# Loading the first of three weight blocks one step ahead in a layer kernel's first stage

## The chip, the cores and the metric

The kernel runs on one core of a Trainium2 chip. The metric is the device time of one execution in microseconds (us). One execution of the kernel before was also recorded by the hardware profiler; all times of single instructions are from that record and count from the start of its span.

## The reference

Four sequences of 1024 rows with 256 features go through two layers. Cut to what matters:

```python
x = x + tanh(g_xattn[0]) * attention(layernorm(x), ctx, ctx, mask)          # 77 keys
x = x + tanh(g_ffn[0])   * moe(layernorm(x))      # 8 experts, best 2 of a row, and a shared one
x = x + tanh(g_xattn[1]) * column_attention(layernorm(x), ctx, ctx)         # softmax over queries
x = x + tanh(g_ffn[1])   * gated_ffn(layernorm(x), int weights)             # 768 hidden
```

An expert is `h = silu(x @ w1.T + b1) * (x @ w3.T + b3); h @ w2.T + b2`, with 256 features throughout.

## The kernel before

The kernel has a first stage (attention and shared expert of layer 0, routing, and the setting out of rows by expert), a second stage (71 tiles of 128 rows through their experts), and a third (layer 1). The change is in the first.

**The first stage** goes over 8 groups of 512 rows (`NG = 8`, four tiles of 128 rows each). Group 0 is begun ahead; then step g = 1 to 7 does the attention and normalization of group g and, beside it, the shared expert and the routing of group f = g - 1. Every engine has its own list of instructions in program order, and semaphores join the lists. An engine that waits holds up all that stands behind it on its list; that goes for SyncE's list too, which issues nearly all plain DMAs.

**Expert weights.** In passing, step g also prepares the weights of expert g (step 1 those of experts 0 and 1). An expert has three blocks of 256 KB, c = 0, 1 (w1 and w3) and c = 2 (w2). A block is loaded into the buffer `stage{c}`, of which there is one for each c (`load_expert`, L314, semaphore `stage_in{c}`); ScalarE rounds it to its high part (`expert_high`, through the copy of L704, semaphore `high_done{c}`); VectorE subtracts that and keeps the low part (`expert_low`, L1793, semaphore `low_done{c}`), after which the buffer is free. The load of block (e, c) therefore waits for `low_done{c}` to reach e + 2, the low part of expert e - 1. Where these stand on the lists:

- ScalarE, step g > 1: `expert_high(g, 0)` early, behind two `silu` of the shared expert; then the logits' copy, `silu`, the copies of `n1T`, `ln2_apply` (the normalized rows `n2`, L722, which also wait for the scatter from the same buffer two groups before), `expert_high(g, 1)`, the Exp table and `route_exp`, `t2_copy` (`n2Th`), the softmax, and `expert_high(g, 2)`. In step 1 the three blocks of expert 0 stand where block 0 usually does, and `expert_high(1, 0)` directly before `expert_high(1, 1)`. In step 6 ScalarE also waits, before block 0, for `l1_out`: four copies to DRAM of setup results that lie in the room of that expert's weights.
- VectorE, step g: `residual1(g)` (the attention's residual into `x1`, L1869, which waits for the store of that buffer's last contents, `mid_out`), statistics, routing, `expert_low(g, 0)` in mid-step, `t2_low` (`n2Tl`), `shared_out(f)` (the shared expert's sum, L1894), `ln1_stats(g + 2)`, `route_c`, then `expert_low(g, 1)` and `(g, 2)`. In step 1 the three blocks of expert 0 stand in mid-step, and `expert_low(1, 0)` at the end behind `route_c`, before the other two.
- GpSimd: `rstd_second`, four scatters of the routed rows, `rstd_first(g + 2)`, which waits for `ln1_stats`, four more scatters (L536).
- SyncE, step g: `store_late(g - 1)` (two stores of 256 KB, L327, waiting for `n2Tl`; `t2_copy` later waits for them), `load_expert(g)`, `load_x(g + 2)` (512 KB, L307, waiting for `residual1`), `store_mid(g - 1)` (512 KB, L319, waiting for `shared_out`). Before step 1 stand `load_x(2)`, `load_expert(0)` and six loads of layer-1 weights (`small`, L301, semaphore `l1_in`, for which TensorE waits in `keys` at the end of step 1 and VectorE in step 2). Behind steps 2 to 5 stands a store of zeros, behind step 5 the four `l1_out` copies.

Of the kernel before, what the change touches and what calls it, by code (L numbers as in the profile page):

```python
# [14 lines left out]
NG = T // (P * GT)  # L15
# [22 lines left out]
def flamingo_kernel(nc, i, out):  # L38
    ctx = ExitStack()
    with ctx:  # L40
        sems = {}

        def sem(name):
            if name not in sems:
                sems[name] = ctx.enter_context(nc.semaphore(name))
            return sems[name]
# [203 lines left out]
        def rows(t, g, n=GT):  # L250

            return t[bass.ds(g * (GT * P), n * P), :].rearrange("(p j) d -> p j d", p=P)
# [18 lines left out]
        def above_zero(n):  # L271

            return not isinstance(n, int) or n > 0
# [25 lines left out]
        def _(sp):  # L299
# [3 lines left out]
            def load_x(g, p):  # L303

                if above_zero(GT * (g - 1)):
                    sp.wait_ge(sem("x1_done"), GT * (g - 1))
                sp.dma_start(xin[p], rows(i["x"], g)).then_inc(sem(f"x_in{p}"), 16)  # L307

            def load_expert(e):
                for c in range(3):  # L310

                    sp.wait_ge(sem(f"low_done{c}"), e + 2)
                    src = i["wexp"][bass.ds(e * (3 * P) + c * P, P), :]
                    sp.dma_start(stage[c], src).then_inc(sem(f"stage_in{c}"), 16)  # L314

            def store_mid(f, p):
                sp.wait_ge(sem("x1_done"), GT * (f + 1))
                sp.wait_ge(sem("shared_done"), pairs(f + 1))
                sp.dma_start(rows(xmid, f), x1[p]).then_inc(sem(f"mid_out{p}"), 16)  # L319

            def store_late(f):
                sp.wait_ge(sem("n2Tl_done"), KD * (f + 1))
                half = slice(now(f) * P, GT * P)
                here = slice(f % GB * (GT - now(f)) * P, (f % GB + 1) * (GT - now(f)) * P)
                for q, part in enumerate((n2Th, n2Tl)):
                    dst = late_rows[f // GB, q].rearrange("p (k n) -> p k n", k=KD)[:, :, here]
                    sp.dma_start(dst, part[:, :, half].bitcast(F32)).then_inc(sem("n2T_out"), 16)  # L327
# [26 lines left out]
            def step(g, p, load=True, store=True):  # L354
                if store and g - 1 < HALVED:
                    store_late(g - 1)
                load_expert(g)
                if load:
                    load_x(g + 2, p)
                if store:  # L360
                    store_mid(g - 1, 1 - p)

            load_x(2, 0)
            load_expert(0)
            for dst, src in ((wk.rearrange("p k j -> p (k j)"), "wk"), (wv.rearrange("p k j -> p (k j)"), "wv"),
                             (wqT, "wqT"), (wo.rearrange("p k j -> p (k j)"), "wo"), (bqk, "bqk"), (bvr, "bv")):
                small(dst, i[src], "l1_in")
            step(1, 1)

            sp.wait_ge(sem("filled"), 3)  # L370
            small(vo0[96:97, :, :], i["bo"].unsqueeze(1).broadcast_to([1, B, D]), "bo_in")
            for g in range(2, NG):
                step(g, g % 2, load=(g + 2 < NG))
                if g < 6:
                    spare = xs[SPARE + (g - 2) * 2 * P:SPARE + (g - 1) * 2 * P, :].rearrange("(a p) d -> p a d", p=P)
                    small(spare, zeros.unsqueeze(1).broadcast_to([P, 2, D]), "spare_out")
                if g == 5:
                    sp.wait_ge(sem("setup_copied"), 7)
                    sp.wait_ge(sem("bo_in"), 16)
                    small(kq_kept, kq0.rearrange("p k b s -> p (k b s)"), "l1_out")  # L380
                    small(kb_kept[0:64], kb0[0:64], "l1_out")
                    small(kb_kept[64:KV], kb0[64:KV], "l1_out")
                    small(vo_kept, vo0.rearrange("p b d -> p (b d)"), "l1_out")
# [2109 lines left out]
```

## Time and profile before

| | us |
|---|---|
| median of 3 runs | 645.39 |
| lowest and highest | 642.05, 647.87 |
| the profiled execution | 644.71 |
| its span, first to last instruction | 643.0 |

The mean granted TensorE clock of the span was 0.984 of full speed. TensorE was busy for 93% of the span, VectorE 69%, ScalarE 57%, GpSimd 39%. The first stage takes the first quarter of the span or a little more. A busy share is an average over stages, so what a change in one stage is worth has to be read from that stage's waits and from the chain of work that ended last: the profile follows that chain back from the last instruction, at each step to whatever released it.

### The profile page before, as it was taken

Reading aid. Unit: us, or ns where it says so; the run is one execution under the profiler, and the core shown is the slowest. Engines: PE = TensorE matmul, PEld = TensorE weight load, DVE = VectorE, ACT = ScalarE, POOL = GpSimd, SP = SyncE. Lnnn points to the kernel's source line nnn. Section 1 sums busy time; section 2 is a strip of 40 time slices with the busy share of each in tenths; the row PEclk is TensorE's granted clock in tenths of the full one; section 3 lists DMA queues with packets and bytes.
Section 4 is the critical chain, followed back from the end, with each engine's and each line's share of the span. In section 5 each row is a group of like instructions: output and inputs, shape, how many; then the busy total and the mean of one; then the engine's idle time right before and its main releaser. Section 6 shows DMA issues by size and latency. Waiting matters only on the chain.

```text
span 643.0 us, 12725 instructions
## 1 busy us (share of the span) xinstructions
PE 597.0 (93%) x3562; PEld 494.3 (77%) x3562; DVE 443.5 (69%) x1321; ACT 363.9 (57%) x806; POOL 248.2 (39%) x315
## 2 busy tenths in 40 slices
PE   7899999888977999999999999699899799999997
PEld 6667787765756888888888888586768677877886
DVE  5988887775744666666666663567888678867654
ACT  6687778863623455555555553155665574674633
POOL 4445465444450445322323236577424730410100
PEclk9899999998998999999999999899999989999999
DMA  7444665443265933333333317632101510100000
GB/s 204 142 153 167 206 229 175 156 166 131 87 250 179 310 109 102 108 108 100 107 109 101 106 59 265 216 113 74 42 17 62 172 63 33 67 1 33 34 34 34
DMA packets 46658, 77.53 MB, mean 121 GB/s; under 512 B 7604, under 2 KB 31615, under 8 KB 46335
## 3 DMA queue, kind: packets, MB, share of 16 engines
q1 hardware_dynamic: 38521, 57.55, 26.9%
q0 software_dynamic: 7344, 19.14, 9.0%
q8 instruction: 33, 0.54, 0.3%
q14 instruction: 34, 0.28, 0.1%
q10 hardware_dynamic: 726, 0.02, 0.1%
HBM read 44.52 MB, written 32.17 MB: 119 GB/s over the span
## 4 chain that ended last, share of the span: by engine, by line
PE 60%; DVE 13%; issue 8%; ACT 7%; DMA 4%; POOL 4%; another core or an unknown queue 3%; SPq 0%; ACTq 0%; POOLq 0%; DVEq 0%
PE bank L1660 12%; PE bank L1211 11%; PE bank L1213 11%; PE bank L1212 10%; DMA rows_by_expert<-n,pos 3%; PE bank L1681 3%; PE bank L1682 2%; PE bank L1513 2%; PE bank L1504 2%; POOL rows_by_expert L536 2%; PE bank L1629 2%; DVE xa L2142 1%; DVE st L1769 1%; DVE st L2151 1%
## 5 line engine op out<-in xcount | busy, mean ns | idle before, releaser
L582 POOL TENSOR_TENSOR yg<-yg,b 128x256 f32<-128x256 f32 x71 | 52.3, 737 | 116.0 <-ACT yg L704 116.0
L2101 DVE TENSOR_TENSOR hb<-bank,b 128x512 f32<-128x512 f32 x71 | 49.1, 692 | 59.4 <-PE bank L1213 59.1
L536 POOL DMA_INDIRECT rows_by_expert<-n,pos x64 | 65.2, 1019 | 56.9 <-DVE pos L1953 40.4
L1660 PE MATMUL bank<-n4Th,wint 128*128 128x512 f32 x192 | 75.7, 415 | 6.0 <-issue 3.8
L624 POOL DMA_INDIRECT yr<-expert_out,out_row x64 | 65.9, 1029 | 20.6 <-issue 17.4
L704 ACT ACTIVATE hTh<-bank 128x256 fp32r<-128x256 f32 x71 | 27.2, 383 | 82.0 <-PE bank L1513 82.0
L1660 PE MATMUL bank<-n4Tl,wint 128*128 128x512 f32 x192 | 72.9, 400 | 0.0
L1211 PE MATMUL bank<-w13h,xTh 128*128 x142 | 56.4, 397 | 0.2 <-DVE xTl L2108 0.2
L1213 PE MATMUL bank<-w13h,xTl 128*128 x142 | 56.0, 394 | 0.0
L1212 PE MATMUL bank<-w13l,xTh 128*128 x142 | 55.8, 393 | 0.0
L2223 DVE TENSOR_TENSOR sl<-bank,sl 128x512 f32<-128x512 f32 x48 | 33.1, 690 | 29.1 <-ACT sl L1013 28.6
L704 ACT ACTIVATE g3h<-sl 128x512 fp32r<-128x512 f32 x60 | 37.7, 628 | 25.9 <-DVE sl L2223 14.3
L1211 PE MATMUL bank<-n2Th,wsh 128*128 128x256 f32 (+1 forms) x128 | 42.7, 334 | 8.3 <-DVE n2Tl L1882 3.3
L1681 PE MATMUL bank<-wint,g3h 128*128 128x256 f32 x192 | 47.8, 290 | 0.6 <-DVE g3l L2228 0.6
L1660 PEld LDWEIGHTS bank<-n4Th,wint 128*128 128x128 f32 x192 | 36.1, 191 | 15.7 <-issue 4.2
L1013 ACT ACTIVATE sl<-bank 128x512 f32<-128x512 f32 x48 | 28.3, 590 | 34.9 <-PE bank L1660 30.5
L1211 PE MATMUL bank<-w2h,hTh 128*128 x142 | 45.8, 323 | 0.3 <-DVE hTl L2105 0.3
L1682 PE MATMUL bank<-wint,g3l 128*128 128x256 f32 x192 | 46.0, 281 | 0.0
L633 POOL TENSOR_SCALAR ve<-mv 128x4 f32<-128x4 f32 x16 | 5.8, 361 | 98.4 <-DVE mv L2155 98.3
L1660 PEld LDWEIGHTS bank<-n4Tl,wint 128*128 128x128 f32 x192 | 36.7, 191 | 8.3
L1212 PE MATMUL bank<-n2Tl,wsh 128*128 128x256 f32 (+1 forms) x128 | 40.4, 316 | 0.0
L1213 PE MATMUL bank<-n2Th,wsl 128*128 128x256 f32 (+1 forms) x128 | 40.3, 315 | 0.0
(299 smaller groups left out, 1783.8 us busy)
## 6 DMA issues: line engine op xcount, KB each, us to landing
xg<-rows_by_expert SPq DMA_DIRECT2D x71, 128.0 KB, 2.1
expert_out<-yg SPq DMA_DIRECT2D x71, 128.0 KB, 1.7
stage<-in_wexp SPq DMA_DIRECT2D x24, 256.0 KB
x_shared<-x SPq DMA_DIRECT2D x8, 512.0 KB
xa<-x_shared SPq DMA_DIRECT2D x4, 1024.0 KB
out<-ost SPq DMA_DIRECT2D x8, 512.0 KB, 2.6
xin<-in_x SPq DMA_DIRECT2D x7, 512.0 KB, 3.5
wint<-in_wint POOLq DMA_DIRECT2D x3, 768.0 KB, 10.9
```

The source lines that it names most:

```text
L536: pool.indirect_dma_start(out=xs, out_offset=bass.IndirectOffsetOnAxis(ap=pos[p][:, k, j:j + 1], axis=0), in_=n2[p][:, j, :], in_offset=No ...
L582: pool.tensor_tensor(yg[s], yg[s], b2[:, bass.ds(e, 1), :].rearrange("p a d -> p (a d)"), ALU.add)\
L624: pool.indirect_dma_start(out=yr[:, c, k, j, :], out_offset=None, in_=ys, in_offset=bass.IndirectOffsetOnAxis(ap=out_row[:, b * GB + c, k, ...
L704: return act.activation(dst, src, ACT.Copy)
L1211: mm(o, ah, bh, start=first, stop=False)
L1212: mm(o, ah, bl, start=False, stop=False)
L1213: return mm(o, al, bh, start=False, stop=final)
L1660: last = mm(bank[:, 2 * (m % 2) + w, :], wt[:, k, m * P:(m + 1) * P], part[c][:, k, :], start=(q == 0 and k == 0), stop=(q == 1 and k == K ...
L1681: mm(bank[:, j, 0:D], g3h[:, k, t], wdv[:, k, :], start=(k == 0), stop=False)
L1682: last = mm(bank[:, j, 0:D], g3l[:, k, t], wdv[:, k, :], start=False, stop=(k == ML - 1))
L2101: tt(hb[p], bank[:, p, :], b13[:, bass.ds(e, 1), :].rearrange("p a n -> p (a n)"), ALU.add)\
L2223: tt(sl3[n % 3], bank[:, 2 * (m % 2) + 1, :], sl3[n % 3], ALU.mult).then_inc(sem("g3_done"), 1)
```

## The change

`load_expert` takes the blocks it is to load. In step g SyncE's list now has blocks 1 and 2 of expert g, then `load_x`, then block 0 of expert g + 1, then `store_mid`. Ahead of the steps, the whole of expert 0 and block 0 of expert 1 are loaded, before the six `l1_in` loads. Buffers, waits and the other engines' lists stay as they are; a block 0 still waits for `low_done0` of the expert before it.

```diff
-            def load_expert(e):
-                for c in range(3):
+            def load_expert(e, parts):
+                for c in parts:
 
                     sp.wait_ge(sem(f"low_done{c}"), e + 2)
                     src = i["wexp"][bass.ds(e * (3 * P) + c * P, P), :]
...
                 if store and g - 1 < HALVED:
                     store_late(g - 1)
-                load_expert(g)
+                load_expert(g, (1, 2))
                 if load:
                     load_x(g + 2, p)
+                if g + 1 < NG:
+                    load_expert(g + 1, (0,))
                 if store:
                     store_mid(g - 1, 1 - p)
 
             load_x(2, 0)
-            load_expert(0)
+            load_expert(0, (0, 1, 2))
+            load_expert(1, (0,))
             for dst, src in ((wk.rearrange("p k j -> p (k j)"), "wk"), (wv.rearrange("p k j -> p (k j)"), "wv"),
                              (wqT, "wqT"), (wo.rearrange("p k j -> p (k j)"), "wo"), (bqk, "bqk"), (bvr, "bv")):
                 small(dst, i[src], "l1_in")
```

## Rows read from the trace of the kernel before

**Rows 1.** Waits of ScalarE to 240 us: who for whom, total us, times, longest.

```profile
ACT w13h L704 <- DMA stage<-in_wexp: 9.1, 6, 4.2
```

**Rows 2.** The chain of waits in steps 1 and 2: start us, us, what.

```profile
37.62 2.56 DMA stage<-in_wexp
...
40.21 0.64 ACT w13h L704
...
43.10 0.49 ACT n2Th L704
...
53.12 3.81 DMA rows_by_expert<-n,pos
```

**Rows 3.** Waits of ScalarE from 60 to 128 us, steps 3 to 5.

```profile
ACT w13h L704 <- DMA stage<-in_wexp: 4.4, 3, 1.6
...
ACT n L722 <- DMA rows_by_expert<-n,pos: 1.3, 3, 0.6
```

**Rows 4.** Timeline of ScalarE in step 6; in brackets the idle time before.

```profile
133.93 0.63 ACT L704 ACTIVATE w13h<-stage 128x512 fp32r<-128x512 f32 x1 [4.20 <-DMA stage<-in_wexp]
...
137.60 1.07 ACT L722 ACTIVATE n<-x,nb,rstd 128x256 f32<-128x256 f32 x2
```

**Rows 5.** Timeline of SyncE's DMA issues, steps 1, 2, 4 and 6.

```profile
22.99 1.11 SPq L301 DMA_DIRECT2D wk<-in_wk  x1
...
26.03 0.42 SPq L301 DMA_DIRECT2D bvr<-in_bv  x1
28.20 0.58 SPq L327 DMA_DIRECT2D late_rows<-n2Th  x1
28.82 0.62 SPq L327 DMA_DIRECT2D late_rows<-n2Tl  x1
37.62 1.53 SPq L314 DMA_DIRECT2D stage<-in_wexp  x3
...
45.65 0.33 SPq L319 DMA_DIRECT2D x_shared<-x  x1
...
48.73 1.53 SPq L314 DMA_DIRECT2D stage<-in_wexp  x3
...
87.59 1.96 SPq L314 DMA_DIRECT2D stage<-in_wexp  x3
...
128.22 0.34 SPq L301 DMA_DIRECT2D vo_kept<-vo  x1
```

**Rows 6.** Timeline of VectorE in steps 1, 2, 3 and 6.

```profile
43.61 1.29 DVE L1882 TENSOR_TENSOR n2Tl<-bank,n2Th 128x512 fp32r<-128x512 f32 x2 [2.29 <-ACT n2Th L704]
...
48.02 1.29 DVE L1793 TENSOR_TENSOR w13l<-stage,w13h 128x512 fp32r<-128x512 f32 x2
...
50.56 1.65 DVE L1869 SCALAR_TENSOR_TENSOR x<-bank,pscale,xin 128x256 f32<-128x256 f32 x4
...
77.07 0.69 DVE L1793 TENSOR_TENSOR w13l<-stage,w13h 128x512 fp32r<-128x512 f32 x1
...
135.54 0.19 DVE L1899 TENSOR_TENSOR logit<-bank,gbias 128x32 f32<-128x32 f32 x1 [1.90 <-PE bank L1284]
```

**Rows 7.** The page's DMA issues: KB each, median us from issue to landing.

```profile
out<-ost SPq DMA_DIRECT2D x8, 512.0 KB, 2.6
```

**Rows 8.** Stretches: us, busy us of each engine, granted clock, DMA share, GB/s.

```profile
core 0: us, PE busy (x) PEld busy (x) DVE busy (x) ACT busy (x) POOL busy (x), PEclk, DMA share, GB/s
20.00:21.00 1.00, 0.00 (x0) 0.00 (x0) 0.97 (x5) 0.00 (x0) 0.90 (x2) 1.00 1.01 371
22.00:25.00 3.00, 3.00 (x16) 3.00 (x16) 2.83 (x9) 2.35 (x10) 0.87 (x3) 0.50 0.52 169
50.50:57.00 6.50, 6.50 (x47) 5.25 (x46) 6.43 (x37) 3.86 (x9) 4.26 (x5) 1.00 0.73 260
66.00:72.00 6.00, 5.23 (x34) 4.18 (x33) 5.01 (x20) 4.41 (x10) 4.43 (x5) 1.00 0.98 330
...
77.00:81.00 4.00, 4.00 (x30) 2.74 (x29) 2.92 (x14) 3.93 (x8) 0.99 (x1) 1.00 0.01 4
```

**Rows 9.** Timeline of GpSimd in step 6: the last scatter.

```profile
132.34 0.96 POOL L536 DMA_INDIRECT rows_by_expert<-n,pos  x1 [0.30 <-issue]
```

## The prediction

> **What bounds the kernel now.** The change touches SyncE's list in the first stage alone (the seven steps g = 1 to 7, up to about 175 us), so I read that stage. First the waits of ScalarE: before the high half of an expert block it stands still for a `stage` load 6 times, 9.1 us in all [rows 1]. That is all the change can aim at. Then the chain that ended last, to see which of it the end feels. The chain of step 1 runs through one such load: VectorE frees `stage0` at 37.6, the load of block 0 of expert 1 lands 2.56 us after issue, ScalarE copies it, goes on to the Exp table and `n2Th`, VectorE's `n2Tl` and statistics follow, then GpSimd's scatter, and its landing releases ScalarE's `n2` in step 2 [rows 2]. In steps 2 to 5 the chain goes round: `n2`, `n2Th`, `n2Tl`, statistics, scatter, landing of the scatter, next `n2`. No `stage` load is on it there: in steps 3 to 5 ScalarE stands 4.4 us for the loads, and a little later it still stands 1.3 us for the scatter [rows 3]. A stall ahead of a wait that comes later anyway costs only what it pushes past that wait. In step 6 it is different: ScalarE stands 4.20 us for the load, and `n2` at 137.60 follows without any wait [rows 4]; here the load sets the time.
>
> Of the 9.1 us, then, 4.2 in step 6 are real, 4.4 in steps 3 to 5 hardly, and 0.5 are left for steps 1 and 2 [rows 1, 3, 4].
>
> **Step 1: what the moved load is put in front of.** The new call after `load_expert(0, ...)` waits for `low_done0` of expert 0, which VectorE gives at 37.6. The load itself is issued there today too, at 37.62 [rows 2, 5], so it gains nothing; but SyncE runs its list in order, and two things that today are issued during the wait now come behind it: the six `l1_in` loads (22.99 to 26.45, 3.46 us of SyncE's time) and `store_late(0)`'s two stores (28.20 to 29.44, 1.24 us) [rows 5]. Blocks 1 and 2 of expert 1 and `load_x(3)` stand behind these. Block 0 issued at 37.62 takes 0.35 us, so block 1 is issued at 37.97 + 3.46 + 0.05 + 1.24 = 42.7, where today all three are out by 39.15 [rows 5]. It lands 2.56 us later [rows 2], at 45.3. ScalarE wants it at 40.21 + 0.64 = 40.85, right behind the copy of block 0 [rows 2]: a stall of about 4.4 us. Behind it on ScalarE are the Exp table, `n2Th` and the softmax; VectorE already stands 2.29 us for `n2Th` there [rows 6], so nothing covers it and the whole goes to the chain. Lower end: `wk` took 1.11 us and its five neighbours about 0.43 each [rows 5]; at 0.43 the stall is 3.7. Upper end: 512 KB of late rows are in the queues just ahead, and another 0.8 us for one block in a jam (below) would make it 5.2. I take **+4.4**, nearest to the rows of this very place. TensorE's `keys()` waits for the `l1_in` loads, issued until 41.4 now; they land some 2.6 us later [rows 7], at 44, and `n2Tl` is due at 43.6 + 4.4 = 48 [rows 6], so the stall hides it; uncovered it would be about a microsecond. The late stores must be out before `n2Th` of step 1; they land before block 1 does.
>
> **Step 2: a store behind a later semaphore.** In step 1, `load_expert(2, (0,))` stands ahead of `store_mid(0)`. It waits for `low_done0` of expert 1, and for this expert alone VectorE makes that at the end of the step, after `shared_out` and `route_c`: 48.02 plus 0.68, so 48.7 [rows 6]. Today `store_mid(0)` is issued at 45.65 [rows 5]. It then comes out at 48.75 + 0.35 = 49.1. VectorE's `residual1(2)` waits for its landing and begins at 50.56 today, and from there to 57 VectorE is busy for 6.43 of 6.50 us [rows 6, 8]. A lone 512 KB store from SBUF lands after 2.6 us [rows 7], so at 51.7; the 256 KB load is ahead of it in the queues, worth 262 KB at the 330 GB/s of a jam = 0.8 us [rows 8], so at 52.5 at worst without other traffic. The wait is 1.1 to 1.9 us, and VectorE's chain to `n2` of step 2 has no gap that takes it up. I take **+1.6**; from 0.8 (the store lands early) to 3 (scatter traffic shares the queues). The load of block (2, 0) is issued at 48.75 where today it is at 48.73 [rows 5]: no gain in this step either. From step 2 on `low_done0` comes from mid-step, well ahead of `shared_out`, so `store_mid` is not held again.
> The Trainium skill, page "DMA: Bandwidth & Descriptors", section "Anatomy of one DMA — SWDGE (gpsimd) path", fits a DMA as about 2.0 us plus bytes at 436 GB/s, 3.2 us for this store. The row has 2.6 [rows 7]; by the page this term would be 2.2 and the result 0.6 us later.
>
> **Steps 3 to 5.** VectorE frees `stage0` at 77.07 + 0.69 = 77.76 in step 3 [rows 6], and the next load is issued at 87.59 today [rows 5]; in the new order it goes out ten microseconds sooner, into a quiet stretch (DMA share 0.01 from 77 to 81, against 0.98 in the jam from 66 to 72) [rows 8]. So the stalls of 4.4 us vanish. What is late next is the scatter's landing, 1.3 us in all [rows 3], then VectorE's `sil` product. 256 KB less in the jam can bring the landing forward by at most the same 0.8 us a step; ScalarE can use at most the 1.3 us that it stands there, and where the jam has run dry before the last scatter there is nothing to bring forward. I take **-0.9**, from 0 to -1.3.
>
> **Step 6.** Block (6, 0) is there long before. But ScalarE also waits there for `l1_out`, the copies of `kq0`, `kb0`, `vo0` that lie in that expert's room. The last, `vo_kept`, is issued at 128.22 [rows 5] and lands no sooner than 130.8 (2.6 us) [rows 7], a little later in the jam: 131.2. So 2.7 of the 4.20 us go. Then VectorE's 1.90 us of idleness (for TensorE, which has the logits) [rows 6] bounds the gain on its chain, and the last scatter, issued at 132.34 [rows 9], lands some 3.8 us later [rows 2], at 136.1, against `n2` at 137.60. I take **-1.4**, from -0.5 to -2.0. For step 7 nothing is left of the 9.1 us [rows 1, 3, 4], so one load less at its head changes nothing.
>
> **Sum.** +4.4 + 1.6 - 0.9 - 1.4 = +3.7 us. The profiled execution took 644.71 us (643.0 of span, 1.7 around it), 0.7 below the median of 645.39; on the median the sum gives **649 us**, 0.6% up. A measurement of this kernel can tell about 1%, 6.5 us, from no change.
>
> **Rivals.** *Not slower: early loads pay.* All 9.1 us of waiting are won back [rows 1] and step 1 costs less, because blocks 1 and 2 land sooner than I put them. With the lower ends of steps 1 and 2 (+3.7, +0.8) against -9.1, it is 640.8. For: step 6 stands with nothing behind the stall. Against: the scatter wait directly behind the other stalls [rows 3] and `l1_out`. With step 6 alone at its best and the lower ends elsewhere: +4.5 - 1.3 - 2.0 = +1.2, 646.6. It decides only if block (1, 1) is out by 38.3, which the list forbids. The Trainium skill, page "DMA: Bandwidth & Descriptors", section "Rules for kernel authors", would have a DMA issued early and waited for late; by that rule this rival is what one expects. Chance 0.18 for anything below 647.
> *Slower by over 1%: the hole in step 1 spreads.* TensorE stands about 4 us more between `keys()` and step 2. After a hole from 20 to 21 the granted clock was 0.50 from 22 to 25 [rows 8], which is 1.2 instead of 2.4 GHz; three such microseconds cost 1.5 us of TensorE's work at the head of step 2. I take it at nothing since `residual1(2)` stands for its store then; without that cover it is +1.5. Besides, store, late rows, expert loads and `x` now leave in one bunch 3.4 us later than today, beside the scatter, which could land that much later: 3.4 against VectorE's 1.6, 1.8 more. 649.1 + 1.5 + 1.8 = 652.4. It decides when the scatter of step 2 lands later than VectorE's own delay. Chance 0.24.
> The Trainium skill, page "TensorE: Matmul & The Clock Gate", section "Why this matters for your kernels", asks for no long gaps between bursts of matmuls; that is this rival's first half.
> *That it does not do what it says* holds for steps 1 and 2 and is in the sum.
>
> **How the numbers follow.** Forecast (647 to 651.8) 0.58, not slower 0.18, slower by over 1% 0.24. Of the 0.18 some 0.04 lie below 638.9. Range: all lower ends give +4.5 - 3.3 = +1.2, the not-slower rival reaches below it, and single runs spread from 642 to 647.9 already, so the low end is 643.5; the upper end takes in the slower rival, 653.5. Faster 0.04, same 0.72, slower 0.24.
>
> **What would show it.** Step 1: the six `l1_in` issues and the late pair at about 38 to 42.7, and a ScalarE wait of some 4 us for `stage` before the second copy of expert 1. Step 2: `x_shared` issued behind a `stage` load and a VectorE wait ahead of `residual1(2)`. Steps 3 to 5: no `stage` waits, longer scatter waits. Step 6: a shorter wait of about 1.5 us before the copy. I am wrong if block (1, 1) lands before 43, if `residual1(2)` does not wait, or if the period of steps 3 to 5 shrinks by over 0.5 us each.

## The result and the profile after

| | before | after |
|---|---|---|
| median, us (16 runs each) | 645.43 | 650.71 |
| lowest to highest, us | 642.05 to 653.21 | 648.41 to 654.69 |
| profiled execution, us | 644.71 | 648.95 |
| its span, us | 643.0 | 647.2 |
| mean granted clock in it | 0.984 | 0.979 |

The ratio of after to before is **1.0081, 95% interval 1.006 to 1.0103**: slower by 5.2 us (3.9 to 6.6). The forecast was 649 in 643.5 to 653.5, 0.6% slower, which is less than the 1% that the prediction took as the bound of what can be told; the interval of 16 runs each does tell 0.8% from no change.

Where it went is best seen from one instruction that comes once a step, VectorE's shared sum in `shared_out` (`x<-bank,gains,x`). Its starts in the two profiled executions:

| step | 1 | 2 | 3 | 4 | 5 | 6 | 7 |
|---|---|---|---|---|---|---|---|
| before, us | 44.82 | 64.15 | 84.27 | 104.17 | 124.06 | 144.79 | 171.58 |
| after, us | 49.90 | 71.78 | 92.18 | 111.74 | 131.49 | 151.63 | 175.87 |
| lag, us | 5.08 | 7.63 | 7.91 | 7.57 | 7.43 | 6.84 | 4.29 |
| gained (+) or given back (-) in the step | +5.08 | +2.55 | +0.28 | -0.34 | -0.14 | -0.59 | -2.55 |

Of step 1's 5.08 us, 0.28 are there before the change bites: `stage0` is free at 37.90 in this record and at 37.62 in that of before [rows 2]. The spans end 4.2 us apart, so in these two records nothing behind the first stage adds to the lag.

**Step 1.** SyncE's issues in after (the first column is the start, the second how long SyncE took with its waits). They answer to [rows 5], whose `wk` left at 22.99 (`...` marks lines left out):

```profile
19.19 19.03 SPq L314 DMA_DIRECT2D stage<-in_wexp  x4
38.27 0.43 SPq L301 DMA_DIRECT2D wk<-in_wk  x1
...
40.62 0.42 SPq L301 DMA_DIRECT2D bvr<-in_bv  x1
41.09 0.58 SPq L327 DMA_DIRECT2D late_rows<-n2Th  x1
41.72 0.62 SPq L327 DMA_DIRECT2D late_rows<-n2Tl  x1
42.38 1.28 SPq L314 DMA_DIRECT2D stage<-in_wexp  x2
...
53.81 0.33 SPq L314 DMA_DIRECT2D stage<-in_wexp  x1
54.26 0.36 SPq L319 DMA_DIRECT2D x_shared<-x  x1
```

The first line is four loads in one entry: the fourth is block (1, 0), which waits until 37.9 and holds the whole list for it. Everything that left from 23 to 29.4 now leaves from 38.27 to 42.34. ScalarE's waits to 240 us (total, times, longest) answer to [rows 1], where the `stage` loads had 9.1 us in 6 waits:

```profile
ACT w13h L707 <- DMA stage<-in_wexp: 5.0, 1, 5.0
...
ACT probsT L707 <- remote: 2.2, 1, 2.2
...
ACT w13h L707 <- DMA vo_kept<-vo: 2.0, 1, 2.0
...
ACT n L725 <- DMA rows_by_expert<-n,pos: 0.9, 1, 0.9
```

The six waits have become one, of 5.0 us (4.97 in the timeline), and it is the one in step 1. (`remote` stands where no queue or engine of the program is named as releaser.) The chain through steps 1 and 2, which answers to [rows 2], shows that all of it is felt:

```profile
42.38 3.60 DMA stage<-in_wexp
...
48.18 0.49 ACT n2Th L707
...
53.81 0.33 SPq L314
54.26 3.61 DMA x_shared<-x
...
58.38 1.66 DVE x L1872 x4
```

Two lines answer two questions. The first: block (1, 1) lands 3.60 us after issue, not 2.56 as the block in [rows 2]. The fourth: in step 2 the chain no longer ends in the scatter but in the store of `x1`. VectorE's timeline of the same stretch (in brackets the idle time before), against [rows 6]:

```profile
48.69 1.29 DVE L1885 TENSOR_TENSOR n2Tl<-bank,n2Th 128x512 fp32r<-128x512 f32 x2 [7.09 <-ACT n2Th L707]
49.90 0.74 DVE L1897 SCALAR_TENSOR_TENSOR x<-bank,gains,x 128x512 f32<-128x512 f32 x1
...
53.09 1.28 DVE L1796 TENSOR_TENSOR w13l<-stage,w13h 128x512 fp32r<-128x512 f32 x2
...
58.38 1.66 DVE L1872 SCALAR_TENSOR_TENSOR x<-bank,pscale,xin 128x256 f32<-128x256 f32 x4 [2.66 <-DMA x_shared<-x]
```

`n2Tl` waits 4.80 us longer than before (7.09 against 2.29): that is step 1's cost without the offset. `residual1(2)` waits 2.66 us for a store that could not leave before the low half at 53.09 was made.

**The clock.** Windows of after, columns as in [rows 8]:

```profile
44.00:46.00 2.00, 1.47 (x5) 0.67 (x4) 0.00 (x0) 0.00 (x0) 1.63 (x2) 1.00 0.92 281
46.00:49.00 3.00, 0.00 (x0) 0.00 (x0) 0.31 (x1) 2.97 (x5) 0.00 (x0) 1.00 0.85 283
...
50.00:56.00 6.00, 5.30 (x25) 5.31 (x26) 5.55 (x20) 4.36 (x10) 3.00 (x4) 0.50 0.21 49
...
57.00:60.00 3.00, 3.00 (x16) 1.96 (x15) 1.62 (x5) 1.21 (x3) 1.83 (x2) 1.00 1.05 343
```

TensorE does nothing from 46 to 49, and from 50 to 56 the granted clock is 0.50, the 1.2 GHz level. It is the same pair as 20 to 25 us in [rows 8], twice as long and in a place where before had neither: there TensorE was busy through 46 to 49 us and the clock was 1.00 from 44 to 56.

**Steps 3 to 5.** ScalarE has no `stage` wait left there and no scatter wait either, against 4.4 and 1.3 us in [rows 3]. What VectorE waits for from 72 to 134 us shows why the steps are no shorter:

```profile
DVE x L1872 <- PE bank L1200: 3.3, 3, 1.3
```

Three waits, one a step, of `residual1` for TensorE's attention values; before had one such wait in the three steps, of 0.8 us. ScalarE's `n2Th` still holds VectorE for 3.4 us there, against 4.5 before.

**Step 6.** ScalarE, against [rows 4], and the step's scatter on the chain:

```profile
139.17 0.63 ACT L707 ACTIVATE w13h<-stage 128x512 fp32r<-128x512 f32 x1 [2.00 <-DMA vo_kept<-vo]
...
144.43 1.09 ACT L725 ACTIVATE n<-x,nb,rstd 128x256 f32<-128x256 f32 x2 [0.86 <-DMA rows_by_expert<-n,pos]
```

```profile
139.78 4.62 DMA rows_by_expert<-n,pos
```

The 4.20 us for the block have become 2.00 for `vo_kept`, and behind it 0.86 for a scatter that lands 4.62 us after issue.

### The profile page after: what moved, and what is told of

Its sections match the earlier page's. It is cut to its first block, busy times and chain, and to the rows that moved or that the text cites. A ratio compares the mean times of both kernels' runs of the same rounds, so it can differ in the third digit from the quotient of the medians.

```text
span 647.2 us, 12725 instructions
## 1 busy us (share of the span) xinstructions
PE 599.9 (93%) x3562; PEld 498.1 (77%) x3562; DVE 443.6 (69%) x1321; ACT 363.5 (56%) x806; POOL 248.3 (38%) x315
## 4 chain that ended last, share of the span: by engine, by line
PE 57%; DVE 18%; issue 8%; ACT 7%; another core or an unknown queue 4%; DMA 3%; POOL 2%; SPq 1%; DVEq 0%; ACTq 0%; POOLq 0%
PE bank L1663 12%; PE bank L1214 10%; PE bank L1216 10%; PE bank L1215 10%; PE bank L1684 3%; PE bank L1685 2%; PE bank L1516 2%; PE bank L1507 2%; PE bank L1632 2%; DVE xa L2145 1%; DVE x L1872 1%; DVE st L1772 1%; DVE sil L1890 1%; DVE n2Tl L1885 1%
## 5 line engine op out<-in xcount | busy, mean ns | idle before, releaser
L1214 PE MATMUL bank<-n2Th,wsh 128*128 128x256 f32 (+1 forms) x128 | 44.7, 349 | 12.8 <-DVE x L1897 5.2
L1684 PE MATMUL bank<-wint,g3h 128*128 128x256 f32 x192 | 47.8, 290 | 0.6 <-DVE g3l L2231 0.6
L1215 PE MATMUL bank<-n2Tl,wsh 128*128 128x256 f32 (+1 forms) x128 | 41.9, 327 | 0.0
L1216 PE MATMUL bank<-n2Th,wsl 128*128 128x256 f32 (+1 forms) x128 | 41.7, 326 | 0.0
```

The lines of the kernel that those rows point to most:

```text
L1214: mm(o, ah, bh, start=first, stop=False)
L1215: mm(o, ah, bl, start=False, stop=False)
L1216: return mm(o, al, bh, start=False, stop=final)
L1684: mm(bank[:, j, 0:D], g3h[:, k, t], wdv[:, k, :], start=(k == 0), stop=False)
```

## The experiments

The theory after the result had four parts: SyncE's issue order costs the 5 us of step 1; in step 2 the store behind the later semaphore costs 2.5; half clock and scatter lie hidden beside it; the later steps return some 2 us. The main rivals: step 2 is the half clock's doing; or the early load of step 7 is what pays. The chips of the three groups of runs differ (before took 652.41, 652.74 and 646.5 us there), so ratios alone are compared. All step lengths, from shared sum to shared sum in each kernel's one profiled execution, stand in a table behind the last run.

**Undo step 1 alone.** Everything of the change but the load of block (1, 0):

```diff
-            load_expert(1, (0,))
...
-                load_expert(g, (1, 2))
+                load_expert(g, (1, 2) if g > 1 else (0, 1, 2))
```

> The changed kernel with step 1's queue put back: block 0 of expert 1 is loaded with its blocks 1 and 2, behind the six l1_in loads and the late stores; all later moves stay. Theory A (ScalarE's stall in step 1 costs 5 us, VectorE's wait for the store in step 2 costs 2.5, steps 6 and 7 give 3 back): the stall is gone, the store wait stays, so about 645 us, 5 below the changed kernel and level with the one before. Rival B (the 2.5 us of step 2 are TensorE's half clock after the hole in step 1, not the store): both go, about 643. Rival C (the loads' traffic costs, not the queue's order): little changes, about 650.

Ratio 1.0023 (0.9996 to 1.005), level with before as theory A had it. No hole on TensorE, no half clock, and still step 2 takes 21.87 us, held by the store alone, as VectorE shows:

```profile
54.42 1.66 DVE L1871 SCALAR_TENSOR_TENSOR x<-bank,pscale,xin 128x256 f32<-128x256 f32 x4 [2.63 <-DMA x_shared<-x]
```

**Undo step 2 alone.** The store goes ahead of the early load in step 1:

```diff
+                if store and g == 1:
+                    store_mid(g - 1, 1 - p)
                 if g + 1 < NG:
                     load_expert(g + 1, (0,))
-                if store:
+                if store and g > 1:
                     store_mid(g - 1, 1 - p)
```

> The changed kernel with store_mid(0) put back ahead of the load of block 0 of expert 2, in step 1 alone; the hole in step 1 stays. Theory A: VectorE's residual1 of step 2 no longer waits for the store, about 648 us, 2.5 below the changed kernel. Rival B (half clock after the hole): TensorE's products come late anyway, under 1 us is won, about 650.

Ratio 1.0052 (1.0027 to 1.0077). The wait of step 1 stays (4.90 us), and the store is out in time; yet step 2 is 21.29 us. Of theory A's 2.5 us the step won 0.59 against after, so that here rival B was nearer. `residual1(2)` now waits for TensorE's values at half clock, and `n` on ScalarE for the scatter:

```profile
58.73 1.66 DVE L1874 SCALAR_TENSOR_TENSOR x<-bank,pscale,xin 128x256 f32<-128x256 f32 x4 [1.25 <-PE bank L1202]
```

```profile
65.75 1.09 ACT L727 ACTIVATE n<-x,nb,rstd 128x256 f32<-128x256 f32 x2 [0.71 <-DMA rows_by_expert<-n,pos]
```

**Both undone.**

> The changed kernel with both put back, so that only the loads from step 2 on are early. Theory A: 645.4 less the 3 us of steps 6 and 7, about 642.5. Rival B gives the same. Rival C: about 650. If the gain of step 7 is an accident of this one record, about 645.

Ratio 0.9993 (0.9969 to 1.0018), level with before; theory A's 642.5 us, a ratio of 0.9955, lies outside. In step 2 neither store nor half clock is there, and the step still takes 21.75 us. ScalarE:

```profile
59.36 1.09 ACT L726 ACTIVATE n<-x,nb,rstd 128x256 f32<-128x256 f32 x2 [2.11 <-DMA rows_by_expert<-n,pos]
```

The last scatter lands 6.2 us after its issue at 53.10, against 3.81 in [rows 2]. The block's load, waiting until 48.71, holds what follows on SyncE's list (the late rows go out at 49.86 instead of 46.79): from 47.8 to 49.8 us the DMA share is 0.00 and 0.08, where before had 0.92 and 0.89, and what was held then leaves beside the scatter. That this is what makes the scatter late is argued and not shown: the kernel with 22 fillers below has a scatter as late without it.

**Step 1's load alone**, in the kernel before:

```diff
-                load_expert(g)
+                load_expert(g, (0, 1, 2) if g > 1 else (1, 2))
...
             load_expert(0)
+            load_expert(1, (0,))
```

> The kernel before with one line moved: block 0 of expert 1 loaded ahead of the six l1_in loads; everything else as before. Theory A: the 5 us stall of step 1 alone, about 650.4 us, and no store wait. Rival B: the half clock behind the hole on top, 651.5 to 653. Rival C: no change, 645.

Ratio 1.0089 (1.0053 to 1.0125); theory A's 1.0077 and rival B's 1.0094 to 1.0118 all lie inside, so the trace decides. The stall is 4.79 us. The store is not held here, and step 2 takes 21.48 us; TensorE, VectorE and the windows:

```profile
54.10 0.58 PE L1212 MATMUL bank<-n2Th,wsh 128*128 128x256 f32 x1 [5.35 <-DVE x L1895]
```

```profile
61.37 1.66 DVE L1870 SCALAR_TENSOR_TENSOR x<-bank,pscale,xin 128x256 f32<-128x256 f32 x4 [2.23 <-PE bank L1198]
```

```profile
54.00:56.00 2.00, 1.90 (x9) 1.90 (x10) 1.93 (x12) 1.98 (x6) 0.23 (x1) 0.50 0.56 217
56.00:58.00 2.00, 2.00 (x11) 2.00 (x11) 1.93 (x6) 1.23 (x3) 1.65 (x2) 0.50 0.88 309
58.00:60.00 2.00, 2.00 (x11) 2.00 (x11) 1.11 (x4) 0.57 (x1) 1.69 (x2) 0.50 0.93 263
```

So three waits, each alone, make step 2 longer by 2.2 to 2.5 us (store 21.87, scatter 21.75, half clock 21.48, against 19.33), and all together by 2.55. (In the four kernels further down whose DMA issues are those of before up to the scatter of step 2, that step took 19.78 to 20.54 us, with 0.4 to 1.1 us of waiting for the scatter: against those, all of these prices are half a microsecond or more lower.) The times point the same way and are too coarse to show it: this run's +0.89% and the +0.23% of the run without it add up to 1.12%, the change, which has both, costs 0.81%, and the intervals are 0.2 to 0.4% to either side.

**Is it the half clock? Idle matmuls in the hole.** The kernel of the last run, with 128x128 matmuls into unused columns behind `keys()`:

```diff
                     keys()
+                    pe.wait_ge(sem("rrow_done"), 1)
+                    for _ in range(40):
+                        mm(bank[:, 7, 2 * P:3 * P], ident, ident, start=True, stop=True)
```

> e4_only_step1 (only block 0 of expert 1 ahead of the l1_in loads) with 40 idle matmuls behind keys, which fill TensorE's hole in step 1; their results are used by nobody. If the half clock behind the hole costs what e4's step 2 shows over the record before, step 2 falls from 21.5 to 19.4 us and the whole is 2 us below e4, at +0.55% on before; if not, it stays at +0.9%.

Ratio 1.0167 (1.0114 to 1.0221): this run missed its aim. The 40 calls ran as 80 matmuls, for 9.09 us, and TensorE began the step's work at 54.05, 3.7 us after the shared sum had started at 50.32:

```profile
45.20 9.09 PE L1366 MATMUL bank<-ident 128*128 128x128 f32 x80
54.05 0.36 PE L1212 MATMUL bank<-n2Th,wsh 128*128 128x256 f32 x1
```

The clock stayed at 1.00, but the filler itself was late work. With 22 calls instead:

> e4_only_step1 with 22 idle matmuls (128x128, a bank column range that nothing uses) on TensorE's list behind the keys of step 1, in place of the 40 of f4_warm. At f4_warm's 9.09 us for 40 they take 5.0 us, from about 45.2 to 50.2, and so fit in the hole that the late block leaves (up to about 51), where the 40 outlasted it by 3 us. Step 1 keeps its stall of 4.8 us. Theory (the half clock behind the hole is what lengthens step 2 from 19.3 to 21.5): no half-clock stretch between 49 and 60, step 2 back at 19.3 to 19.9, ratio to before about 1.0057. Rival (step 2 is late for another reason, for example the late rows and x leaving beside the scatter): clock full, step 2 still 21 or more, ratio about 1.009 as in e4_only_step1.

Ratio 1.0149 (1.0105 to 1.0192), step 2 21.91 us: the number expected of the theory did not come. The trace says why. TensorE, VectorE, ScalarE and a window:

```profile
46.60 5.07 PE L1366 MATMUL bank<-ident 128*128 128x128 f32 x44
53.23 0.38 PE L1212 MATMUL bank<-n2Th,wsh 128*128 128x256 f32 x1 [1.55 <-DVE x L1898]
```

```profile
58.17 1.65 DVE L1873 SCALAR_TENSOR_TENSOR x<-bank,pscale,xin 128x256 f32<-128x256 f32 x4
```

```profile
67.14 1.09 ACT L723 ACTIVATE n<-x,nb,rstd 128x256 f32<-128x256 f32 x2 [2.56 <-DMA rows_by_expert<-n,pos]
```

```profile
54.00:56.00 2.00, 2.00 (x19) 2.00 (x18) 1.86 (x12) 1.97 (x4) 0.97 (x2) 1.00 0.85 329
```

The filler fits, the clock is full in step 2, and `residual1(2)` starts 5.74 us after the shared sum, as before (50.56 less 44.82), with no wait: the 2.23 us for TensorE's values were the half clock's. Then the scatter lands 6.39 us after its issue, and ScalarE stands 2.56 us for it:

```profile
60.73 6.39 DMA rows_by_expert<-n,pos
```

One cover was taken off and the next lay under it. The late scatter itself is not explained by the order of the issues: behind the shared sum the store leaves after 0.84 us, the three loads after 3.91 and the last scatter after 8.30, in before after 0.83, 3.91 and 8.30, and there it landed 3.81 us later; in the four kernels further down it took 4.3 to 5.0. So of the three prices in step 2 the scatter's is the least certain. Why this kernel is slower in all than the one without the filler is not settled either. Its profiled execution has a longer stall in step 1 (5.91 us; block (1, 1) landed 4.71 us after its issue and not 3.60; with 40 calls the stall was 5.94), and two half-clock stretches in step 6 (at 137 and 147 us), which took 23.62 us; its other runs have no trace.

**The 4.8 us of step 1, split.** Late rows ahead of the waiting load:

```diff
-                if store and g - 1 < HALVED:
+                if store and 0 < g - 1 < HALVED:
                     store_late(g - 1)
...
             load_expert(0)
+            store_late(0)
             load_expert(1, (0,))
```

> e4_only_step1 with the two late stores of group 0 taken out of step 1 and put ahead of the load of block (1, 0), so that only the six l1_in loads stand between that load and block (1, 1). It splits the stall of 4.8 us. Theory (the stall is SyncE's issue time behind the waiting load: 3.46 us of l1_in and 1.24 us of late stores): block (1, 1) is issued 1.2 us sooner, at about 41.4, and the stall is 3.6. Rival (the load lands late because 512 KB of late rows are ahead of it in the DMA queues): the stall falls by 1.24 plus most of the 1.0 us by which the landing took longer than before, to 2.6. Either way the hole on TensorE shrinks by as much, and step 2 may keep its full clock; ratio 1.004 to 1.007.

and, the other way, the six `l1_in` loads ahead of it and the late rows behind:

```diff
-            load_expert(1, (0,))
             for dst, src in ((wk.rearrange("p k j -> p (k j)"), "wk"), ...
                 small(dst, i[src], "l1_in")
+            load_expert(1, (0,))
```

> e4_only_step1 with the load of block (1, 0) put behind the six l1_in loads, but still ahead of the two late stores. The other part of the split. Theory (issue time): the l1_in loads leave during the wait again, block (1, 1) goes out at 37.97 + 1.24 = 39.3 and lands at 41.9 to 42.9; the stall is 1.1 to 2.0 us, no hole, no half clock, ratio 1.001 to 1.003. Rival (it is the late rows in the queues): the stall stays near 2.5 to 3 although only 1.24 us of issues stand in the way.

Ratios 1.0125 (1.0079 to 1.0172) and 1.0062 (1.0024 to 1.0099). SyncE's issue and ScalarE's copy of block (1, 1), first with the late rows ahead:

```profile
41.98 0.90 SPq L314 DMA_DIRECT2D stage<-in_wexp  x2
...
45.80 0.63 ACT L706 ACTIVATE w13h<-stage 128x512 fp32r<-128x512 f32 x1 [3.77 <-DMA stage<-in_wexp]
```

then with the `l1_in` loads ahead, and VectorE in step 2:

```profile
41.09 1.09 SPq L314 DMA_DIRECT2D stage<-in_wexp  x2
...
44.57 0.63 ACT L705 ACTIVATE w13h<-stage 128x512 fp32r<-128x512 f32 x1 [1.88 <-DMA stage<-in_wexp]
...
55.37 1.66 DVE L1870 SCALAR_TENSOR_TENSOR x<-bank,pscale,xin 128x256 f32<-128x256 f32 x4 [1.08 <-PE bank L1198]
```

The stall falls by 1.02 and by 2.91 us, near the 1.25 us (41.09 to 42.34 in after) and the 2.8 us (38.27 to 41.04) that SyncE spends on the two groups. That is the issue order, as the theory had it for both stalls. What is left is the landing: 3.5 to 3.8 us from issue to copy in either, where [rows 2] had 2.56, whichever group stands ahead; what makes it slow stays open. The expected ratios (1.004 to 1.007 and 1.001 to 1.003) both lie below the measured ones, and the second run has a hole and half clock where none was expected. The two runs also give the price of the half clock by size: TensorE idle 5.35, 3.17 and 2.39 us (step 1's load alone, then these two), `residual1(2)` waits 2.23, 2.17 and 1.08 us, step 2 takes 21.48, 21.40 and 20.30. The ratio of the first of the two lies above that of the run with the longer stall; their intervals overlap, and the difference is not explained.

**The later steps.** Block 0 early from expert 3 on. Step 1 is as before, and step 2 up to the load of block (3, 0), which is new there and leaves at 60.56 us:

```diff
-                load_expert(g)
+                load_expert(g, (1, 2) if g in (3, 4, 5, 6, 7) else (0, 1, 2))
                 if load:
                     load_x(g + 2, p)
+                if g + 1 in (3, 4, 5, 6, 7):
+                    load_expert(g + 1, (0,))
```

> The kernel before through step 2 (steps 1 and 2 have its queue word for word); from expert 3 on block 0 is loaded a step early. Theory A2 (step 2 grows by some 2.4 us as soon as a load waiting for the end of step 1 stands in front of that step's other DMAs, by the store, by the half clock or by the late scatter; steps 5 to 7 give 3 us back): step 2 lasts 19.3 to 19.5 us as in the record before, the whole is 2.5 to 3 us faster than before. Rival (the gain of step 7 is not the load's): within 0.5 to 1 us of before.

Ratio **0.9966** (0.9939 to 0.9993), 2.2 us (0.5 to 4.0) faster than before; step 2 lasts 19.99 us. The early loads do pay where the semaphore that they wait for comes in mid-step. In step 6 a wait of 1.9 us for `vo_kept` remains. The same with the four `l1_out` copies moved up to step 5, behind the early load of block (6, 0):

> As f1_from3, and the four l1_out copies go out in mid-step 5, behind the early load of block 0 of expert 6, where the DMA queues are quiet, and not at its end. Theory A2: ScalarE's wait of 2.0 us for vo_kept in step 6 goes, the jam at the head of step 6 is 0.8 MB smaller, the scatter lands sooner; step 6 loses up to 1.5 us more, the whole 3.5 to 4.5 us faster than before. Rival (step 6 is held by VectorE's own list): no more than f1_from3.

Ratio 0.9966 (0.9934 to 0.9998): the wait for `vo_kept` is gone and nothing is gained of the 1 us or more that was expected on top. In its profiled execution TensorE stands idle for 2.8 of the 3 us from 126 to 129 instead, the clock is at 0.50 from 130 to 132, and step 5 is longer by 1.4 us.

Only the block of expert 7, and only that of expert 6 (the lists of the first diff cut to one number):

> The kernel before with block 0 of expert 7 alone loaded a step early. Theory A2 (the head of step 7 is held by something that a smaller jam of DMA traffic shortens): step 7 lasts 24.3 us between the shared sums where the record before has 26.8, the whole 2 to 2.5 us faster. Rival (accident of one record): step 7 unchanged, the whole level.

> Before, with the early load of block 0 for expert 6 alone (issued in step 5 behind the load of x); everything else as before. It measures the term of step 6 by itself. The prediction's term: -1.4 us in step 6 (ratio 0.9978), from -0.5 to -2.0, with a ScalarE wait for vo_kept of 1.5 us in the place of the 4.2 us for the stage. Rival 1 (the gain stops earlier because the scatter of that step lands later, as the chain of after shows with 4.6 us): -0.6 (0.9991), ScalarE waits 0.9 us for the scatter behind a vo_kept wait of 2.0. Rival 2 (the whole 4.2 us come back): 0.9935. The interval of five rounds tells rival 2 from the rest; between the first two the record's step lengths decide.

Ratios 1.0005 (0.9978 to 1.0033) and 0.9985 (0.9957 to 1.0012). Expert 7's block alone gains nothing that shows, and the 2 to 2.5 us of theory A2 lie outside its interval; ScalarE's longest wait in that kernel's step 7 has no DMA of the program as its releaser:

```profile
ACT sil L782 <- remote: 7.5, 2, 5.0
```

Expert 6's alone has a step 6 of 20.28 us. By the profile ScalarE waits there neither for `vo_kept` nor for the scatter, one or both of which were expected, but twice for nothing that it can name (`issue`):

```profile
135.65 0.63 ACT L706 ACTIVATE w13h<-stage 128x512 fp32r<-128x512 f32 x1 [0.83 <-issue]
...
137.22 0.59 ACT L706 ACTIVATE logitT<-bank 8x512 f32<-8x512 f32 x1 [0.94 <-issue]
```

The step lengths of all kernels, us:

| kernel | step 2 | 3 | 4 | 5 | 6 | 7 |
|---|---|---|---|---|---|---|
| before | 19.33 | 20.12 | 19.90 | 19.89 | 20.73 | 26.79 |
| after | 21.88 | 20.40 | 19.56 | 19.75 | 20.14 | 24.24 |
| step 1 undone | 21.87 | 20.46 | 19.83 | 19.80 | 19.99 | 24.49 |
| step 2 undone | 21.29 | 20.08 | 19.77 | 19.80 | 20.49 | 24.97 |
| both undone | 21.75 | 20.31 | 19.78 | 20.00 | 20.42 | 24.49 |
| step 1's load alone | 21.48 | 20.02 | 20.05 | 20.07 | 21.25 | 24.89 |
| ... with 40 fillers | 21.66 | 19.98 | 19.96 | 19.49 | 22.00 | 26.94 |
| ... with 22 fillers | 21.91 | 20.29 | 20.36 | 20.13 | 23.62 | 24.82 |
| ... late rows ahead | 21.40 | 20.01 | 20.21 | 19.72 | 21.04 | 26.43 |
| ... `l1_in` ahead | 20.30 | 19.99 | 20.21 | 19.48 | 20.79 | 24.72 |
| early from expert 3 | 19.99 | 20.44 | 19.80 | 19.81 | 20.12 | 24.49 |
| ... and `l1_out` moved | 20.54 | 19.87 | 20.01 | 21.19 | 20.45 | 24.92 |
| expert 7 alone | 19.97 | 20.23 | 19.26 | 20.20 | 21.26 | 24.91 |
| expert 6 alone | 19.78 | 20.09 | 20.13 | 20.04 | 20.28 | 24.53 |

## Why the prediction was near, and where it missed

The forecast's sum was +3.7 us on the median; measured are +5.2 (3.9 to 6.6). That the sum came so near is in part luck. In the two records the four terms of the forecast measure +4.80, +2.55, -0.20 and -0.59, together +6.6 us: both costs were larger and both gains smaller than forecast. What brings the records back to a lag of 4.29 is step 7, of which the forecast expected nothing.

**Step 1, forecast +4.4: right in mechanism, measured 4.97 of stall and 4.80 of delay.** The list stood as described, and the split runs show that the issue order carries it. Two figures inside were off and largely cancelled: `wk` took 0.43 us to issue at that place and not 1.11 [rows 5], so that block (1, 1) went out 4.48 us after `stage0` came free, against 5.1 by the forecast; and the block landed in 3.60 us and not in 2.56. The forecast had the slow landing as its upper end only.

**Step 2, forecast +1.6: the step that was mis-sized, measured +2.55.** The store left where the forecast had put it (4.36 us after the shared sum, against 4.28), but landed 3.61 us later, above the 2.6 + 0.8 that the forecast had as the worst without other traffic, and `residual1` started another half microsecond after that. The store had company: from 55 to 58 us the DMA share of after is 0.93 to 1.02, as `vo`, the late rows, two expert blocks and the scatters leave right behind it. The fit on the Trainium skill's page "DMA: Bandwidth & Descriptors", section "Anatomy of one DMA — SWDGE (gpsimd) path", is one for DMAs that GpSimd issues; used for this store of SyncE's, as in the forecast, it gives an estimate of 3.2 us. The 3.61 measured here is nearer to that than to the 2.6 of [rows 7], but with the queues full it is no test of the fit. The forecast also had the structure half right: it said that the store's wait covers the half clock. It does: step 2 takes 21.88 us in after with the half clock and 21.87 with step 1 undone and without it. Uncovered, the half clock costs 2.15 us (step 1's load alone) and not 1.5, and a late scatter can be a third cover of about the same depth. To undo one or two of the three gains little in this step.

**Steps 3 to 5, forecast -0.9: missed, measured -0.20.** The `stage` waits went, as said. So did the scatter's, and with it went the forecast's own sign for these steps, longer scatter waits. The failed sentence is the one on what is late next: not the scatter with 1.3 us to win and then VectorE's `sil` product, but `residual1`, which stands 3.3 us for TensorE's values. By these waits the work of TensorE between the shared sum and those values sets the period there; no run shortens it, so that is a reading and not shown.

**Step 6, forecast -1.4: right in mechanism, too large in size.** `vo_kept` took the place of the `stage` wait with 2.00 us (1.5 forecast), and the scatter, forecast to land after 3.8 us, took 4.62 and asked another 0.86. The step came out 0.59 us shorter; over the table, step 6 takes 19.99 to 20.49 us, 20.28 in the middle, in the seven kernels with that load early, and 20.73 to 21.26, 21.04 in the middle, in the five without it (the two with fillers left out): some 0.8 us. Expert 6 alone gives 0.9985, within which -0.6 and -1.4 both lie.

**Step 7, forecast "changes nothing": the record had -2.55, which the forecast does not explain.** The table shows two lengths of that step, 24.2 to 25.0 and 26.4 to 26.9 us. The long one stands in 3 of 7 kernels without the early block (7, 0), before among them, and in none of 7 with it; in the three, and in none of the other eleven, the clock is at 0.50 some 10 to 14 us into the step. But four without the block have the short one too, and the block alone measures 1.0005. That it makes the long form rarer is possible and not shown. Before's one profiled execution had the long form, so a part of the -2.55 may be that execution's and not the change's, which would fit the lag of the two records (4.29 us) being smaller than the 5.2 of the ratio.

**The rivals.** "Early loads pay" was wrong for the change and right for its second half: from expert 3 on they bring 2.2 us, where the forecast's terms for these steps came to 2.3 together. How the 2.2 divide over the steps is not settled: the block of expert 6 alone gives 0.9985 and that of expert 7 alone 1.0005, neither of them clear of no change. It failed on step 1 as the forecast said: block (1, 1) was out at 42.38, far from 38.3. "The hole spreads" described what is there, hole and half clock (and, in kernels without the store's wait, a late scatter), but they lie under the store's wait instead of on top of it. The Trainium skill, page "TensorE: Matmul & The Clock Gate", section "Why this matters for your kernels", warns of gaps between bursts of matmuls; the trace agrees (0.50 from 50 to 56 behind the empty stretch of 46 to 49), and step 2 of the changed kernel is no longer for it (21.88 us against 21.87 without it), for it was covered.

## What to carry to other kernels

On an in-order list of DMA issues a load that waits for a semaphore costs what stands behind it, not itself: before moving one forward, write down each issue it passes, when its semaphore comes for every pass of the loop (the first one above all), and who waits for those issues. Where several waits end within a microsecond or two of each other, price them as a maximum and not as a sum, and expect that removing one shows the next. And when a stall in a loop goes, look for the engine that closes the ring next before counting the gain.

## What was not expected of the hardware

- A 256 KB load landed 2.56 us after its issue in before, 3.60 in after with a DMA share of 0.92 (44 to 46 us), and 4.71 with 22 fillers.
- The scatter that `n2` of step 2 waits for landed 3.81 us after its issue in before and 6.39 with 22 fillers, though SyncE's DMAs and the scatters left at the same times after the shared sum in both; it took 6.2 where they left later (both undone). What sets it stays open.
- Behind an idle stretch of TensorE of 2.39 us (with `l1_in` ahead) the granted clock was 0.50 from 50 to 53 us; behind 5.35 us (step 1's load alone) from 54 to 60.
- ScalarE stands 5.0 us in step 7 of the kernel with expert 7's block alone, and 2.2 in after, for something that no queue or engine of the record names ("remote"). What it is stays open.
